# Turned keys moved and multiplied by halves, with query sets of two tiles, in a four-layer attention stack on eight cores

### Which function is being tuned?

```
x = x + L0(_gn(x))   # 7x7 windows, 4 key/value heads shared by 12
x = x + L1(_gn(x))   # dense over 1024 tokens, relative positions
x = x + L2(_gn(x))   # dense over 1024 tokens
x = x + L3(_gn(x))   # dense, relative positions
attn = softmax(q @ k.T * scale + bias);  out = (attn @ v) @ w_proj + b_proj
```

### Which lines change?

In kind 1 the ring is split in two: `turns`, two buffers of 16 KB per partition into which tiles are flipped, and `ring`, three targets of 8 KB. A group is moved as two halves of eight transfers each, with the same size and number of transfers in all. Half h goes to target h % 3 and is multiplied by `half_values`, with 256 query columns, half 0 at step 4g+9 and half 1 at step 4g+11. `VALUE` goes from 7 to 9, so outputs are read two steps later. SP no longer waits for the landing of the former group; it waits until the product of half h-3 is done. DVE's `flip` waits for the moves out of the buffer that it writes again, no longer for a product. The fill puts the turns of the values at steps 8 and 9 (from 6 and 7) and the keys at 10 to 14 (from 8 to 13).

Kind 1 uses query sets of two tiles, as kind 2 did, made one step ahead of their first tile; kind 0 has three sets instead of two, each made at step 4k-6 instead of 4k-3. Storage is rearranged for it: `vt` now lies under the third target, so the values of pairs 2 to 5 are turned through the queries' storage of a pair of heads that is done (`value_turn`), and the first move into that target waits for the turns of pair 1.

```diff
-PARTS = (4, 4, 2)
+PARTS = (4, 2, 2)
-VALUE = (8, 7, 4)
+VALUE = (8, 9, 4)
-RING = 3
-SET_RING = 2
+HALVES_OF = 2 * GROUPS_OF
+MOVES = SQUARES * SQUARES // 2
+TURN_RING = 2
+KEY_RING = 3
+SET_RING = (3, 2, 2)
+VALUE_AFTER = (9, 11)
...
-    Fill(16, ((0, 0, 1, 1, 2, 2), (3, 3, 4, 4, 5, 5)), ((8, 8, 9, 9, 10, 10), (11, 11, 12, 12, 13, 13)), (6, 7)),
+    Fill(16, ((0, 0, 1, 1, 2, 2), (3, 3, 4, 4, 5, 5)), ((10, 10, 11, 11, 12, 12), (13, 13, 13, 14, 14, 14)), (8, 9)),
...
-        if self.kind == 2:
+        if self.kind:
             k = (s + 1) // 2 if s % 2 else 0
         else:
-            k = (s + 3) // 4 if s % 4 == 1 else 0
+            k = (s + 6) // 4 if s % 4 == 2 else 0
...
-            def move(u, group):
-                sp.wait_ge(S["flipped"], u.at("flipped", GROUP * (group + 1)))
-                if group:
-                    name, count = moved_all(u, group - 1)
-                    sp.wait_ge(S[name], count)
+            def move(u, half):
+                if half % 2 == 0:
+                    sp.wait_ge(S["flipped"], u.at("flipped", GROUP * (half // 2 + 1)))
+                if half == KEY_RING - 1:
+                    sp.wait_ge(S["v_ps"], u.at("v_ps", 4))
+                if half >= KEY_RING:
+                    sp.wait_ge(S["value_ps"], u.at("value_ps", half - KEY_RING + 1))
...
+                def half_values(half):
+                    group = half // 2
                     head = group * GROUP // QT
-                    name, count = moved_all(u, group)
+                    name, count = moved_all(u, half)
                     pe.wait_ge(S[name], count)
-                    pe.wait_ge(S["o_dve"], u.at("o_dve", group))
+                    cols = slice(half % 2 * HALF // 2, (half % 2 + 1) * HALF // 2)
...
                     for kt in range(QT):
-                        half = kt % 2
-                        mm = pe.matmul(pvb[half * D:(half + 1) * D, 0, :], vals[:, head // 2 % 2, kt, head % 2, :],
-                                       key_tile(group, kt), start=(kt < 2), stop=(kt >= QT - 2))
+                        side = kt % 2
+                        mm = pe.matmul(pvb[side * D:(side + 1) * D, 0, cols], vals[:, head // 2 % 2, kt, head % 2, :],
+                                       key_tile(half, kt), start=(kt < 2), stop=(kt >= QT - 2))
...
-                    if g % GROUP == 0 and group >= 2:
-                        dve.wait_ge(S["value_ps"], u.at("value_ps", group - 1))
+                    if g % GROUP == 0 and group >= TURN_RING:
+                        for half in range(2):
+                            name, count = moved_all(u, 2 * (group - TURN_RING) + half)
+                            dve.wait_ge(S[name], count)
```

More of the change, by code:

```diff
@@ L155 @@
     "flipped": by_kind(0, TILES[1], 0),
-    "moved0": by_kind(0, 16 * MOVES * GROUPS_OF // 2, 0), "moved1": by_kind(0, 16 * MOVES * GROUPS_OF // 2, 0),
+    **{f"moved{i}": by_kind(0, 16 * MOVES * HALVES_OF // KEY_RING, 0) for i in range(KEY_RING)},
 }
@@ L217, in set_at, with halves_at @@
     def set_at(self, s):
-        if self.kind == 2:
+        if self.kind:
             k = (s + 1) // 2 if s % 2 else 0
         else:
-            k = (s + 3) // 4 if s % 4 == 1 else 0
-        return k if SET_RING <= k < self.sets else None
+            k = (s + 6) // 4 if s % 4 == 2 else 0
+        return k if SET_RING[self.kind] <= k < self.sets else None
+    def halves_at(self, s):
+        found = []
+        for half in range(2):
+            group, rest = divmod(s - VALUE_AFTER[half], GROUP)
+            if rest == 0 and 0 <= group < GROUPS_OF:
+                found.append(2 * group + half)
+        return found
     def last_steps(self):
@@ L371, in out_low, with move_from, move_to, key_tile @@
             return x_low[:, i, 0, :]
[L373 to L377, removed]
         def flipped_tile(g):
-            spread = ring[:, flip_slot(g // GROUP), :] \
+            spread = turns[:, g // GROUP % TURN_RING, :] \
                 .rearrange("p (b k t i) -> p k b t i", b=SQUARES, k=QT, t=GROUP)
             return spread[:, :, :, g % GROUP, :]
[L384 to L394, removed]
+        def move_from(half, a, b):
+            a += half % 2 * SQUARES // 2
+            return turns[a * SQUARE:(a + 1) * SQUARE, half // 2 % TURN_RING, b * TOK:(b + 1) * TOK]
+        def move_to(half, a, b):
+            return ring[b * SQUARE:(b + 1) * SQUARE, half % KEY_RING, a * TOK:(a + 1) * TOK]
+        def key_tile(half, kt):
+            keys = ring[:, half % KEY_RING, :].rearrange("p (a k c) -> p a k c", a=SQUARES // 2, k=QT)
+            return keys[:, :, kt, :]
+        def moved_all(u, half):
+            name = f"moved{half % KEY_RING}"
+            return name, u.at(name, 16 * MOVES * (half // KEY_RING + 1))
+        def set_of(kind, k, part):
+            if kind == 0 and k % SET_RING[0]:
+                return sets[:, k % SET_RING[0] - 1, part, :]
+            both = (sa, sl)[part]
+            if kind == 0:
+                return both[:]
+            wide = PARTS[kind] * P
+            return both[:, k % SET_RING[kind] * wide:(k % SET_RING[kind] + 1) * wide]
+        def value_turn(kind, n):
+            return x[:, n - 2, 1, :] if kind == 1 and n >= 2 else vt[:]
+        def value_split(n):
+            return (vop0, vop1)[n % 2]
         units = [Unit(layer) for layer in range(LAYERS)]
@@ L452, in dense_steps @@
                     if s % GROUP == 1 and s > GROUP:
-                        move(u, s // GROUP - 1)
+                        for half in range(2):
+                            move(u, 2 * (s // GROUP - 1) + half)
             for u in units:
@@ L848, in unit @@
                     if kind == 1:
-                        if u.out_of(s) is not None:
-                            group_values(u.out_of(s))
+                        for half in u.halves_at(s):
+                            half_values(half)
                     elif 0 <= g < u.tiles and g % 2 == 0:
@@ L960, in v_round @@
                         return
[L961 removed]
+                    act.activation(value_split(n)[:, 4 * g:4 * g + 4, :, 0, :],
                                    bank.rearrange("p (t e d) -> p t e d", t=4, e=2),
@@ L1092, in pair_high @@
                     act.activation(out_high(i), x[:, i, 0, :], ACT.Copy).then_inc(S["o_high"], 1)
-                for k in range(SET_RING if kind else 0):
+                for k in range(SET_RING[kind] if kind else 0):
                     set_high(k)
@@ L1294, in v_read @@
                     dve.wait_ge(S["v_high"], u.at("v_high", n * 2 + g + 1))
-                    high_part, rest = (vop[:, n % 2, 4 * g:4 * g + 4, :, part, :] for part in range(2))
+                    high_part, rest = (value_split(n)[:, 4 * g:4 * g + 4, :, part, :] for part in range(2))
                     dve.tensor_tensor(rest, bank.rearrange("p (t e d) -> p t e d", t=4, e=2),
@@ L1516, in scale @@
                         .then_inc(S["scaled"], 1)
-                for k in range(SET_RING):
+                for k in range(SET_RING[kind]):
                     if kind == 0:
```

58 lines of the change are left out of this document (32 added, 26 removed).

### Where does the old version spend its time?

The page is one execution under the profiler, slowest core; times in us unless marked ns, Lnnn a source line. Parts: engine busy times, 40 slices in busy tenths (PEclk is TensorE's granted clock), DMA queues, the critical chain, the costliest instruction groups (busy, mean ns, idle before and its releaser), DMA issues.

```text
span 1663.9 us, 19046 instructions; the slowest of 8 cores (1653.7 to 1663.9 us)
## 1 busy us (share of the span) xinstructions
PE 1418.2 (85%) x6684; PEld 1026.4 (62%) x6684; DVE 1002.1 (60%) x1567; ACT 747.4 (45%) x1339; POOL 559.0 (34%) x506
## 2 busy tenths in 40 slices
PE   5999888999879888896789978788876689799997
PEld 4778877775646555553467855445543357688876
DVE  6237785534556676777545367767767836644553
ACT  2247774237534444454223455444544502345552
POOL 0236662120433444343111244443443311323220
PEclk9999999999989999998899999989988879889999
DMA  4510002320256466656632145666676551300002
GB/s 118 133 29 1 2 1 74 148 61 29 54 139 149 112 143 153 147 131 150 149 122 104 48 112 119 148 158 137 139 164 140 128 137 64 98 27 24 25 10 58
DMA packets 58062, 161.53 MB, mean 97 GB/s; under 512 B 15344, under 2 KB 16368, under 8 KB 57840
## 3 DMA queue, kind: packets, MB, share of 16 engines
q1 hardware_dynamic: 54816, 152.71, 37.4%
q10 hardware_dynamic: 3152, 7.61, 1.2%
HBM read 52.51 MB, written 7.08 MB: 36 GB/s over the span
## 4 chain that ended last, share of the span: by engine, by line
PE 52%; DVE 16%; SPq 13%; ACT 6%; DMA 5%; issue 5%; POOL 3%; ACTq 0%; DVEq 0%; POOLq 0%
SPq L443 13%; PE pvb L811 8%; DVE negmax L1354 7%; PE scb L529 4%; ACT probs L1082 4%; PE scb L530 3%; PE scb L531 3%; DMA ring<-ring 3%; PE scb L820 3%; PE scb L824 3%; PE scb L822 3%; PE pjb L529 3%; PE pvb L796 2%; PE pjb L531 2%; PE pjb L530 2%
## 5 line engine op out<-in xcount | busy, mean ns | idle before, releaser
L1515 POOL TENSOR_SCALAR probs<-probs,rinv 128x1024 f32<-128x1024 f32 (+2 forms) x312 | 295.6, 949 | 567.6 <-DVE rinv L1359 567.5
L1082 ACT ACTIVATE probs<-scb,negmax 128x1024 f32<-128x1024 f32 (+2 forms) x248 | 222.7, 898 | 210.1 <-DVE negmax L1354 209.2
L811 PE MATMUL pvb<-ring,vals 128*64 128x512 f32 x768 | 216.0, 714 | 106.0 <-DMA ring<-ring 106.0
L1472 POOL TENSOR_TENSOR wlow<-wraw,whigh 128x768 fp32r<-128x768 f32 x82 | 151.4, 1847 | 434.1 <-ACT whigh L912 434.1
L1354 DVE TENSOR_REDUCE negmax<-scb 128x1 f32<-128x1024 f32 (+2 forms) x248 | 234.8, 947 | 102.8 <-PE scb L748 84.5
L1385 DVE STREAM_TRANSPOSE ring<-probs 128x1024 f32<-128x1024 f32 x192 | 237.3, 1236 | 0.8
L811 PEld LDWEIGHTS pvb<-ring,vals 128*64 128x64 f32 x768 | 60.2, 162 | 238.1 <-issue 120.1
L529 PE MATMUL pjb<-xh,whigh 128*128 128x512 f32 x348 | 145.3, 417 | 28.1 <-ACT vals L958 13.0
L1378 DVE TENSOR_TENSOR x<-pvb,x 64x512 f32<-64x512 f32 (+1 forms) x77 | 50.2, 652 | 185.4 <-ACT x L1042 185.0
L530 PE MATMUL pjb<-xl,whigh 128*128 128x512 f32 x348 | 137.8, 396 | 0.0
L531 PE MATMUL pjb<-xh,wlow 128*128 128x512 f32 x348 | 137.5, 395 | 0.0
(11 more groups left out here) (178 smaller groups left out, 2893.1 us busy)
## 6 DMA issues: line engine op xcount, KB each, us to landing
ring<-ring SPq DMA_DIRECT2D x768, 128.0 KB, 2.3
wraw<-wq_in SPq DMA_DIRECT2D x24, 384.0 KB, 4.4
wraw<-wo_in SPq DMA_DIRECT2D x24, 384.0 KB, 3.4
wraw<-wk_in SPq DMA_DIRECT2D x20, 384.0 KB, 3.1
wraw<-wv_in SPq DMA_DIRECT2D x20, 384.0 KB, 3.2
x_mid<-x ACTq DMA_DIRECT2D x12, 512.0 KB, 5.3
probs<-x_mid SPq DMA_DIRECT2D x12, 512.0 KB, 4.1
x<-xT_in SPq DMA_DIRECT2D x6, 512.0 KB, 10.5
```

What stands on the lines that cost most here:

```text
L811: mm = pe.matmul(pvb[half * D:(half + 1) * D, 0, :], vals[:, head // 2 % 2, kt, head % 2, :], key_tile(group, kt), start=(kt < 2), stop=(k ...
L1082: act.activation(prob_of(kind, g, t), score_of(kind, g, t), ACT.Exp, bias=negmax[:, g % COLS:g % COLS + 1], accum_out=rsum[:, g % COLS:g % ...
L1472: pool.tensor_tensor(wlow[:, slot], wraw[:, slot], whigh[:, slot].bitcast(F32), ALU.subtract) \
L1515: pool.tensor_scalar(prob, prob, rinv[:, g % COLS:g % COLS + 1], 1.0, ALU.mult, ALU.mult) \
```

### What were the times without the change?

| | us |
|---|---|
| median of 3 runs | 1669.24 |
| lowest and highest run | 1668.9, 1670.39 |
| the profiled execution | 1665.84 |
| its span on the slowest core (core 0) | 1663.9 |
| spans of all cores | 1653.7 to 1663.9 |
| PE, DVE, ACT, POOL busy in it | 1418.2, 1002.1, 747.4, 559.0 |

### Faster or slower?

The kernel now needs 5.2% less time.

| | before | after |
|---|---|---|
| median, us | 1669.07 (1668.53 to 1670.39, 4 runs) | 1582.96 (1580.62 to 1583.95, 4 runs) |
| span of the profiled execution | 1663.9 | 1578.8 |

The ratio is 0.9481, 95% interval 0.9465 to 0.9497: 86 us less, where 105 were forecast.

The account below looks back on a forecast made before the run. PE's waits for moved tiles in layers 1 and 2 (45.3 and 60.7 us) were taken as the bound. Gains 31 + 51 + 12 + 4 + 7 = 105 off 1665.84 gave 1561, or 1564 us on the median's scale; range 1525 to 1622.

Parts of the forecast that it names:

- The moves' stall vanishes: Layers 1 and 2: PE's waits for the moves fall from 106 us to under 15 us in all.
- Half a product, 1.9 us: Values product in layers 1 and 2: each half takes 1.8 to 1.9 us, where a whole one takes 3.65.
- Layer 1, 3.8 per filled tile and 3.3 without: Layer 1's 88 tiles: 3.8 us each with fill, 3.3 without, plus 3 for low parts; a gain of 31 us.
- Layer 2: Layer 2's 88 tiles: 3.4 us each with fill, 3.05 without, plus 3 for low parts; a gain of 51 us.
- the loop through the sets: Layers 1 and 2: reduce, exponential, reciprocal, scaling, set and scores tie PE to POOL, 5.8 (layer 2) or 6.3 us per two tiles.
- Start of each dense layer, 12 us: Layers 1 and 2: group 0's first half arrives 4.5 us earlier and is multiplied warm; 6 us per layer, 12 gained.
- Layer 0, 7 us: Layer 0: three sets made three steps earlier cut PE's 13.7 us of waits for POOL's sets; 7 us gained.
- Rest nothing: Values' turn of pairs 2 to 5 and early projections two steps apart: cost nothing, filling PE steps that wait for moves.
- Loads exposed: Rival, chance 0.08: weight loads or start-up exposed, half a product costs 2.8 us; 48 us more, 1612 us.
- a half at the whole price: Rival, chance 0.05: half a product costs a whole one; 123 us more, 1687 us, slower than before.
- A longer loop: Rival, chance 0.13: ScalarE's high parts of sets make the set loop up to 1 us longer; 57 us more, 1621 us.
- The low clock without fill: Rival, chance 0.08: PE's clock stays at half level in tiles without fill; 39 us more, 1603 us.
- Better cover: Rival, chance 0.11: overlap removes key reads, half the fill bank's waits and layer 0's waits; 31 us less, 1533 us.

### Why was the prediction right, and where it was off?

It forecast faster at 1564, with 1525 to 1622 as the range; the time is 1583. By its own steps:

*The moves' stall vanishes: right.* From 106 us to none, forecast under 15. What the working said about why is in part what the runs bear out: the products' places carry the gain. Taken two steps back they cost 192 us of waits with halves as small as after's. The other part, that the first half lands sooner than the group, was not needed: a block at 4g+11 did as well.

*Half a product, 1.9 us: right.* 1.95 on the timeline, and 190.3 us busy for the 1536 matmuls of after against 216.0 for the 768 of before, in which the stalled ones ran at the low clock. The sixteen loads lie inside a half, as the timeline has them:

```profile
1212.24 1.49 PEld L845 LDWEIGHTS pvb<-ring,vals 128*64 128x64 f32 x16 [0.36 <-issue]
1212.24 1.95 PE L845 MATMUL pvb<-ring,vals 128*64 128x256 f32 x16
```

The rule of the Trainium skill that was weighed ("TensorE: Matmul & The Clock Gate", "Part 3: Packing small matmuls") would have exposed them; the trace of after does not agree with it either, and the measurement decides.

*Layer 1, 3.8 per filled tile and 3.3 without: right in size.* The 70 filled tiles took 264.7 us, 3.78 each; the 18 others 62.0, 3.44 with their low parts, forecast 3.3 + 3/17 = 3.48. The gain was forecast as 31 and is 32.7.

*Layer 2: this is the term that was mis-sized.* Forecast 3.4, 3.05 and 3 us for low parts, together 51 of gain; measured 3.53 (247.1 us for 70 tiles) and 3.44 (61.9 for 18), together 38.7. Of the missing 12.3 us, 9 are in the filled tiles and 4 in the others. The step that failed is the loop through the sets, put at 5.8 us per two tiles. It is 7.5 where an addition and a low part fall into it. I had laid both beside the path, since they are VectorE's and no link of the loop; but the loop's own reduce and reciprocal queue behind them on VectorE. The mark that I set, waits for sets over 60 us, was passed (71), and the kernels with sets one step earlier show the price of it: 22 us in all. In the profile of the one with the late high part 10 lie in layer 1 (316.8 us for the 88 tiles), which met its forecast with them in, and 8 in layer 2 (300.8). The other 4 us of layer 2's miss are there without the loop too. About 1.5 of them are in its unfilled stretch, where the windows above show VectorE nearly full; what the rest in the filled tiles is stays open.

*Start of each dense layer, 12 us: too high.* 5.5 were found, and the two tails gave 3.1 of 4. The early half is there, but it was not worth the 4.5 us by which it lands sooner; the first one of layer 2 also took 2.39 us instead of 1.95. Here too the late sets stand in the way. From a layer's first score to its first product it took 33.1 and 29.0 us before, 30.6 and 27.2 in after, and 26.3 and 25.8 in the kernel with earlier sets and the late high part.

*Layer 0, 7 us: 4.4.* The wait went as said; two others took over half of it.

*Rest nothing: about right,* 0.7 us.

*The rivals.* Loads exposed and a half at the whole price fall with 1.95 us. A longer loop by way of ScalarE's high parts of the sets did not come: in layer 2 of after POOL waits for them for 1.1 us in all,

```profile
POOL sl L1546 <- ACT sa L1068: 1.1, 4, 0.3
```

and by way of VectorE it is what happened, at about a fifth of the 57 us. The low clock without fill came in part: the granted clock was 0.91 from 1195 to 1250 us of after, in layer 2 without fill, against 1.00 from 500 to 700, so the sign of 0.95 or more was missed there. Its price is not known apart. The one slice at 0.7 on the page lies behind layer 2, from 1342 to 1381 us. Better cover was out of reach with these sets: 1557.65 is the lowest that any edit of their timing gave.

So 105 was forecast and the spans differ by 85: layer 2 is 12.3 of the difference, the starts 6.5, layer 0 2.6 and the tails 0.9, less 1.7 from layer 1 and 0.7 from the rest.

Three sums of the prediction are off by a little: 359.4 - 329 is 30.4 and not 31; eight transfers 0.63 apart land 6.7 us after the first issue and not 7.3; and eight exposed loads of 0.14 would cost 1.1 us and not 0.9. None of them changes the account.

### What carries over to other kernels?

A transfer's latency that outlasts the lead of its reader was met here by asking later, not by moving less: the same halves asked for two steps earlier made the kernel 4.5% slower than it was before, and both asked for at the later step, in one block, did as well as halves. When a long wait is removed, look at the one that stands beside it and is hidden by it, and cost its loop with everything that its engines do in between, not only with its links. Taking away 60 us of waits for sets was worth 22, and 72 us less of waits for the moves nothing at all when another wait took their place; only a run without the wait tells its price.

### What was not expected of the hardware?

The granted clock was held down on some cores in some executions, by less than to the lower of its two levels (1.2 and 2.4 GHz). In the kernel with earlier sets and a late high part, windows of 1000 to 1150 us on core 0 and on core 4 (us, busy of PE, PEld, DVE, ACT, POOL, PEclk, DMA share, GB/s):

```profile
1000.00:1150.00 150.00, 135.94 (x758) 93.53 (x755) 125.93 (x154) 84.54 (x149) 75.83 (x73) 1.00 0.72 165
```

```profile
1000.00:1150.00 150.00, 143.34 (x681) 98.84 (x682) 115.21 (x141) 76.69 (x135) 66.97 (x65) 0.81 0.66 153
```

Ahead of it, from 500 to 700 us, both had run at 1.00 with PE busy for 191 us. The window at 0.81 holds 681 matmuls, the one at 1.00 758. Core 5 fell with core 4, to 0.81, while cores 6 and 7 show 1.00 in the same window. In the run with both products at 4g+11, PE's timeline has the same product at both granted clocks, on core 7 and on core 0:

```profile
1047.48 3.67 PE L847 MATMUL pvb<-ring,vals 128*64 128x256 f32 x32
```

```profile
1049.61 4.43 PE L847 MATMUL pvb<-ring,vals 128*64 128x256 f32 x32
```

The ratio is 4.43 / 3.67 = 1.21. The kernel before, run beside this one, had executions of up to 1706 us with cores at 0.886 to 0.909, so the faster kernels are not its only ground; whether a fuller PE brings it on more often isn't settled by these runs.
